# A vision tower on one core: rows of the first step made on chip, W0 folded on GpSimd, first relu ahead of later constants, pieces of the later groups at other steps

**Trace summary.** One profiled execution on the slowest core, in us unless ns is written; L12 is line 12 of the kernel. 1 busy time (PEld: TensorE's weight loads), 2 busy tenths in 40 slices (PEclk: granted clock), 3 DMA queues, 4 the chain that ended last, 5 costly groups with the idle time before them and its releaser, 6 DMA issues.

```text
span 842.4 us, 17522 instructions
## 1 busy us (share of the span) xinstructions
PE 827.7 (98%) x6732; PEld 784.2 (93%) x6732; DVE 654.2 (78%) x1123; ACT 565.8 (67%) x941; POOL 477.6 (57%) x723
## 2 busy tenths in 40 slices
PE   8999999999999999999999999999999999999997
PEld 8999999999999999999999999889999998899897
DVE  6777777877889778788889778688876978876566
ACT  2676776786786866776786676667766677645643
POOL 2556565567857566457655748556566754464233
PEclk9999999999999999999999999999999999999999
DMA  5101100100100101001010010010100100000000
GB/s 190 60 2 23 23 6 17 23 10 16 24 4 21 21 4 25 12 12 25 1 24 18 7 23 13 13 19 5 24 12 14 23 1 14 2 4 4 8 4 10
DMA packets 25285, 16.00 MB, mean 19 GB/s; under 512 B 22387, under 2 KB 24037, under 8 KB 24960
## 3 DMA queue, kind: packets, MB, share of 16 engines
q1 hardware_dynamic: 24974, 14.90, 7.4%
q10 hardware_dynamic: 242, 0.16, 0.1%
HBM read 11.68 MB, written 3.38 MB: 18 GB/s over the span
## 4 chain that ended last, share of the span: by engine, by line
PE 87%; DVE 7%; ACT 3%; issue 1%; DMA 1%; SPq 0%; DVEq 0%
PE ps L506 40%; PE ps L492 9%; PE ps L515 8%; PE ps L516 7%; PE ps L517 7%; PE ps L884 4%; PE ps L869 2%; PE ps L870 1%; PE ps L481 1%; DVE buf_r L1377 1%; PE ps L661 1%; PE ps L700 1%; PE ps L640 1%; PE ps L648 1%; DVE buf L1692 1%
## 5 line engine op out<-in xcount | busy, mean ns | idle before, releaser
L1151 POOL TENSOR_TENSOR buf<-buf,mean_a 128x300 f32<-128x300 f32 x510 | 382.5, 778 | 278.7 <-ACT buf L933 274.0
L506 PE MATMUL ps<-gcn_sb,buf 113*128 113x150 f32 x2736 | 388.9, 294 | 1.2 <-DVE buf_r L1377 1.0
L506 PEld LDWEIGHTS ps<-gcn_sb,buf 113*128 113x128 f32 x2736 | 358.9, 189 | 2.1 <-DVE buf_r L1377 1.6
L923 ACT ACTIVATE buf_r<-ps 128x450 fp32r<-128x450 f32 x342 | 185.5, 547 | 107.3 <-PE ps L506 107.3
L1377 DVE TENSOR_TENSOR buf_r<-ps,buf_r 128x450 fp32r<-128x450 f32 x342 | 209.2, 623 | 56.0 <-ACT buf_r L923 54.8
L933 ACT ACTIVATE buf<-ps,c,bn_t 128x900 f32<-128x900 f32 x171 | 188.3, 1101 | 87.7 <-PE ps L517 86.6
L1402 DVE TENSOR_REDUCE buf<-buf 128x12 f32<-128x900 f32 (+1 forms) x171 | 184.6, 1079 | 1.1 <-POOL buf L1151 0.9
L1382 DVE TENSOR_SCALAR buf<-ps 113x512 f32<-113x512 f32 x171 | 117.8, 689 | 84.4 <-PE ps L492 82.9
L515 PE MATMUL ps<-buf_r,w1g_h 128*128 128x450 f32 x342 | 144.0, 421 | 0.3 <-ACT buf L933 0.2
L517 PE MATMUL ps<-buf_r,w1g_l 128*128 128x450 f32 x342 | 125.7, 367 | 0.0
L516 PE MATMUL ps<-buf_r,w1g_h 128*128 128x450 f32 x342 | 125.6, 367 | 0.0
(11 more groups left out here) (181 smaller groups left out, 636.9 us busy)
## 6 DMA issues: line engine op xcount, KB each, us to landing
buf_g<-gx_rows SPq DMA_DIRECT2D x43, 63.3 KB
gx_rows<-gx_parts SPq DMA_DIRECT2D x21, 126.6 KB, 3.7
moe_sb<-moe SPq DMA_DIRECT2D x1, 2064.0 KB, 13.2
x_tile<-x SPq DMA_DIRECT2D x21, 84.4 KB, 3.6
buf_g<-gx_rows SPq DMA_DIRECT2D x42, 42.2 KB
tail_sb<-tail SPq DMA_DIRECT2D x1, 1397.5 KB, 8.5
buf_g<-gx_rows SPq DMA_DIRECT2D x43, 21.1 KB
gcn_sb<-gcn SPq DMA_DIRECT2D x1, 574.0 KB, 4.1
```

Source lines behind the costliest of these rows:

```text
L506: mm = pe.matmul(g_ps[:, v, at:at + 2 * V], h1[:, par, b, :], g("mix", BR)[:, b % 2 * 2 * V:(b % 2 + 1) * 2 * V], start=(k == 0), stop=(k ...
L923: act.activation(gh[:, par, v * HALF:(v + 1) * HALF], g_ps[:, v, :], ACT.Copy).then_inc(g_high, 1)
L1151: a = pool.tensor_tensor(split(h2w[:, par, :], SF)[:, cols, :], split(h2[:, par, :], SF)[:, cols, :], mean_a[:].rearrange("p (a v) -> p a ...
```

**Starting point.**

| | before |
|---|---|
| time, median of 3 runs (lowest to highest) | 844.36 us (843.96 to 844.51) |
| profiled execution: time, span | 844.2 us, 842.4 us |
| TensorE matmul busy | 827.7 us (98%) |
| TensorE weight load busy | 784.2 us (93%) |
| VectorE busy | 654.2 us (78%) |
| ScalarE busy | 565.8 us (67%) |
| GpSimd busy | 477.6 us (57%) |
| chain that ended last, by engine | TensorE 87%, VectorE 7%, ScalarE 3%, issue 1%, DMA 1% |

**Computes.**

```python
B, T, V = (32, 64, 75)
DIMS = [3, 128, 128, 64]
def _layer(x, A, W, b, g, be, m, v, relu):
    x = jnp.einsum('btvc,co->btvo', x, W)
    x = jnp.einsum('uv,btvo->btuo', A, x)
    x = x + b
    x = (x - m) * (g * jax.lax.rsqrt(v + EPS)) + be
    if relu:
        x = jax.nn.relu(x)
    return x
x = _layer(x, A, W0, b0, g0, be0, m0, v0, relu=True)
x = _layer(x, A, W1, b1, g1, be1, m1, v1, relu=True)
x = _layer(x, A, W2, b2, g2, be2, m2, v2, relu=False)
return x.mean(axis=2)
...
h = h + _L0_attn_ref(_layernorm(h, axis=-1), ...)   # mixer, MLP
...                                                 # attention, experts
```

**Modification.** For step 0, twelve small matmuls take the first 12 frames of x (given once more, each column six times, in the new constant `x_first`) to the 18 rows of products in PSUM; ScalarE and VectorE split them and write them into the row buffer. The first row loads leave these 12 frames out. The folding of W0 goes from VectorE to GpSimd, in single operations; its operands now lie in h2 and h2w. The memset of the row buffer is shared between GpSimd and VectorE. Both relus of step 0 stand ahead of the constants of layer 1 and 2 in their engines' order, and layer 0 of step 0 no longer waits for the loads or for `mean_a`. The last layer's weights are folded beside steps 40, 41 and 42. Many pieces of the second, third and last group change their step. The matmuls on the idle tile go from (22, 50, 64, 12) to (22, 28, 6).

Core of the diff; the dictionaries of the second and third group change in the manner of the last one, that of the first only in its line breaks.

```diff
-XR = len(PRODUCTS) * CIN + 3
+X0 = len(PRODUCTS) * CIN
+XR = X0 + 3
...
-WARM = (22, 50, 64, 12)
+WARM = (22, 28, 6)
...
 THIRD_TAIL = dict(
-    probs_1=0, copy_p1=1, values=2, divide=2, turn_y=4, copy_y=4, project=6, add_attention=7, rsqrt_3=7, residual=9,
-    scale_twice=12, turn_tokens=14, tokens_high=14, tokens_low=15, router=17, logits=17, first=24, second=28,
-    router_exp=45, gates=48)
+    probs_1=0, copy_p1=2, values=1, divide=0, turn_y=2, copy_y=3, project=7, add_attention=6, rsqrt_3=2, residual=5,
+    scale_twice=9, turn_tokens=13, tokens_high=14, tokens_low=14, router=18, logits=16, first=21, second=26,
+    router_exp=45, gates=51)
 
 
 LAST = dict(
-    last_layer=1, h_tokens=1, rsqrt_0=1, h_residual=2, x_rsqrt_0=2, normalise_0=4, x_norm_0=4, turn_0=6, scale_0=6,
-    mixer_in=7, copy_xc=7, convolve=7, silu_z=8, silu_xc=9, skip=9, turn_xc=10, copy_tok=10, running_sums=11, gate_y=11,
-    mixer_out=13, add_mixer=13, square_1=13, rsqrt_1=13, add_x=14, normalise_1=17, turn_1=19, scale_1=19, fc1_a=20,
-    fc1_b=21, gelu_a=21, gelu_b=21, fc2=25, add_mlp=24, square_2=24, rsqrt_2=24, x_rsqrt_2=25, normalise_2=28,
-    x_norm_2=28, turn_2=31, scale_2=31, qk_0=32, qk_1=32, rotate_0=32, rotate_1=33, fold=35, keys_a=35, keys_b=35,
-    make_values=36, copy_values=36, scores_0=38, scores_1=39, mask_0=39, mask_1=40, shift_0=41, shift_1=42, exp_0=45,
-    exp_1=45, probs_0=48, probs_1=48, copy_p0=48, copy_p1=48, values=50, divide=50, turn_y=52, copy_y=52, project=53,
-    add_attention=53, rsqrt_3=53, residual=54, scale_twice=56, turn_tokens=58, tokens_high=58, tokens_low=59,
-    router=61, logits=61, first=67, router_exp=67, second=69, gates=71)
+    last_layer=1, h_tokens=1, rsqrt_0=1, h_residual=1, x_rsqrt_0=1, normalise_0=4, x_norm_0=1, turn_0=6, scale_0=4,
+    mixer_in=7, copy_xc=6, convolve=6, silu_z=7, silu_xc=9, skip=11, turn_xc=10, copy_tok=11, running_sums=11,
+    gate_y=10, mixer_out=13, add_mixer=12, square_1=13, rsqrt_1=12, add_x=19, normalise_1=15, turn_1=19, scale_1=19,
+    fc1_a=20, fc1_b=21, gelu_a=21, gelu_b=21, fc2=23, add_mlp=24, square_2=24, rsqrt_2=24, x_rsqrt_2=28,
+    normalise_2=29, x_norm_2=29, turn_2=31, scale_2=31, qk_0=32, qk_1=32, rotate_0=29, rotate_1=31, fold=34,
+    keys_a=33, keys_b=36, make_values=35, copy_values=36, scores_0=39, scores_1=42, mask_0=39, mask_1=42,
+    shift_0=42, shift_1=43, exp_0=45, exp_1=45, probs_0=48, probs_1=48, copy_p0=46, copy_p1=48, values=50,
+    divide=48, turn_y=51, copy_y=51, project=53, add_attention=53, rsqrt_3=46, residual=55, scale_twice=56,
+    turn_tokens=58, tokens_high=58, tokens_low=58, router=62, logits=61, first=61, router_exp=65, second=69,
+    gates=72)
...
-GCN_PARTS = [("at", V), ("w0", C1), ("w0_less", C1), ("w0_more", C1), ("bn0", 2 * C1), ("part", 2),
+GCN_PARTS = [("at", V), ("x_first", SF * X0), ("w0", C1), ("w0_less", C1), ("w0_more", C1), ("bn0", 2 * C1), ("part", 2), ("x_part", 2),
              ("bn1", 5), ("bn2", 5 * C), ("a", V), ("mean_v", P), ("mix", 2 * 2 * V), ("w1", C1), ("w2", C), ("ident", P)]
 FIRST, REST_FROM = "w0", "bn1"
...
-        w0_p = sb("w0_p", [XR, 2, C1], BF16)
-        w0_t = sb("w0_t", [XR, C1])
         at = 2 * BLOCKS * C1
         h1 = buf_1[0:BR, 0:at].rearrange("v (b k c) -> v b k c", b=2, c=C1)
         h2, h2w = (buf_1[:, at + n * 4 * HALF:at + (n + 1) * 4 * HALF].rearrange("p (b n) -> p b n", b=2)
                    for n in range(2))
         sums = buf_1[:, at + 8 * HALF:at + 8 * HALF + SUMS]
+        x0_left = h2[0:X0, 0, :].rearrange("p (a n) -> p a n", a=2)
+        x0_high = h2[0:X0, 1, 0:HALF].bitcast(BF16).rearrange("p (a n) -> p a n", a=2)
+        w0s, w0_t = h2w[0:XR, 0, 0:C1], h2w[0:XR, 0, C1:3 * C1].rearrange("v (a c) -> v a c", a=2)
+        w0_p = h2w[0:XR, 1, 0:C1].bitcast(BF16).rearrange("v (a c) -> v a c", a=2)
         gh, gl = (buf_r[:, n * 4 * HALF:(n + 1) * 4 * HALF].rearrange("p (b n) -> p b n", b=2) for n in range(2))
         w1g_h = sb("w1g_h", [P, C1], F32R)
         w1g_l = sb("w1g_l", [P, C1], F32R)
         mean_a = sb("mean_a", [P, V])
-        w0s = sb("w0s", [XR, C1])
...
-        def load_rows(engine, part, half):
+        def load_rows(engine, part, half, skip=0):
 
             n, row = 3 - part, (0, 3, 5)[part] * CIN
-            engine.dma_start(gxr[row:row + n * CIN, half, :],
-                             gx_rows[part:part + 1, :, half * GF // 2:(half + 1) * GF // 2, :]
-                             .rearrange("p c f v -> p c (f v)").to_broadcast([n, CIN, GF // 2 * V])
+            engine.dma_start(gxr[row:row + n * CIN, half, skip * V:],
+                             gx_rows[part:part + 1, :, half * GF // 2 + skip:(half + 1) * GF // 2, :]
+                             .rearrange("p c f v -> p c (f v)").to_broadcast([n, CIN, (GF // 2 - skip) * V])
                              ).then_inc(rows_loaded[half], 16)
...
-                    sp.wait_ge(ones_ready, 1)
+                    sp.wait_ge(ones_ready, 2)
...
-                        load_rows(sp, part, half)
+                        load_rows(sp, part, half, SF if (j, half) == (0, 0) else 0)
...
-            def layer0(s, free=None):
+            def layer0(s, free=None, made=None):
                 half, k = divmod(s % STEPS, STEPS // 2)
                 for b in range(BLOCKS):
+                    if made is not None and b % (BLOCKS // 2) == 0:
+
+                        pe.wait_ge(made, 2 * b // BLOCKS + 1)
...
             gx_sums(0)
+            for f in range(SF):
+                half, n = divmod(f, SF // 2)
+                mm = pe.matmul(g_ps[0:X0, half, n * V:(n + 1) * V], g("x_first", V)[:, f * X0:(f + 1) * X0], g("at", V),
+                               start=True, stop=True)
+                if n == SF // 2 - 1:
+                    mm.then_inc(x0_summed, 1)
             keep_running(WARM[1])
+            pe.wait_ge(w0_ready, 1)
+            layer0(0, made=x0_ready)
             pe.wait_ge(gcn_rest_loaded, 16)
-            pe.matmul(ps[:, 0, 0:V], g("mean_v", V), g("a", V), start=True, stop=True).then_inc(mean_summed, 1)
-            pe.wait_ge(w0_ready, 1)
-            pe.wait_ge(first_stored, 16)
+            pe.matmul(ps[:, 5, 0:V], g("mean_v", V), g("a", V), start=True, stop=True).then_inc(mean_summed, 1)
             keep_running(WARM[2])
-            pe.wait_ge(mean_ready, 1)
-            pe.wait_ge(rows_loaded[0], LOADS)
-            layer0(0)
-            keep_running(WARM[3])
             pe.wait_ge(h1_ready[0], 1)
             pe.wait_ge(h1_ready[1], 1)
             mix(0)
+            pe.wait_ge(mean_ready, 1)
+            pe.wait_ge(rows_loaded[0], LOADS)
             layer0(1)
...
+            for half in range(2):
+                act.wait_ge(x0_summed, half + 1)
+                act.activation(x0_high[:, half, :], g_ps[0:X0, half, :], ACT.Copy).then_inc(x0_cast, 1)
             act.wait_ge(first_stored, 16)
-            act.wait_ge(ones_ready, 1)
-            load_rows(act, 1, 0)
+            act.wait_ge(ones_ready, 2)
+            load_rows(act, 1, 0, SF)
+            h1_relu(0, 0)
             rsqrt_guess(bn_t[:, 0, C1:])
             act.wait_ge(gcn_rest_loaded, 16)
             act.activation(w1g_h[:], g("w1"), ACT.Copy).then_inc(w1g_high, 1)
-            h1_relu(0, 0)
             g_copy(0, 0)
...
             pool.memset(idle[:], 0.0).then_inc(idle_ready, 1)
             pool.memset(w0_b[:], 0.0).then_inc(pad_rows, 1)
-            pool.memset(buf_g[:], TWO_ONES).then_inc(ones_ready, 1)
+            pool.memset(buf_g[:, 0:1200], TWO_ONES).then_inc(ones_ready, 1)
             pool.wait_ge(gcn_loaded, 16)
-            pool.tensor_tensor(w0s[:], g("w0", XR), g("w0_less", XR), ALU.subtract).then_inc(w0_moved, 1)
+            e, t, s = bn_e[0:XR, 0:C1], bn_t[0:XR, 0, 0:C1], bn_t[0:XR, 1, 0:C1]
+            part, high, left = g("part", XR), w0_p[:, 0, :], w0_t[:, 0, :]
+            link(pool.tensor_tensor(w0s[:], g("w0", XR), g("w0_less", XR), ALU.subtract))
+            link(pool.tensor_tensor(w0s[:], w0s[:], g("bn0", XR)[:, 0:C1], ALU.mult))
+            pool.wait_ge(guess_ready, 1)
+            link(pool.tensor_tensor(s, t, t, ALU.mult))
+            link(pool.tensor_tensor(s, s, e, ALU.mult))
+            link(pool.tensor_scalar(s, s, -0.5, 1.5, ALU.mult, ALU.add))
+            link(pool.tensor_tensor(s, s, t, ALU.mult))
+            link(pool.tensor_tensor(w0s[:], w0s[:], s, ALU.mult))
+            link(pool.tensor_tensor(w0s[:], w0s[:], g("w0_more", XR), ALU.add))
+            link(pool.tensor_copy(high, w0s[:]))
+            link(pool.tensor_tensor(left, high, part[:, 0:1].to_broadcast([XR, C1]), ALU.mult))
+            link(pool.tensor_tensor(left, left, w0s[:], ALU.add))
+            link(pool.tensor_copy(w0_p[:, 1, :], left))
+            link(pool.tensor_tensor(w0_t[:, 1, :], w0_p[:, 1, :], part[:, 1:2].to_broadcast([XR, C1]), ALU.mult))
+            pool.tensor_tensor(w0_b[0:XR, :], w0_t[:, 1, :], left, ALU.add).then_inc(w0_ready, 1)
...
```

(139 more changed lines are left out.)

**Forecast.** TensorE was taken to bound the kernel from about 19 us on, so savings at the start reach the end nearly whole. 844.4 - 1.9 (start) - 1.0 (moved pieces) = 841.5 us, 8 times in 10 within 839.3 to 843.8 us.

**Outcome.** The edit cost 0.68% of the run time.

The changed kernel takes 849.28 us, median of 7 runs (847.8 to 853.0), against 844.26 us before. The ratio is 1.0068, 95% interval 1.0052 to 1.0084: it is slower by 5 us, where 841.5 us was forecast. The profiled execution has a span of 847.1 us.

A forecast was written before the change was run, and what follows sets the result against it.

The forecast's parts named there:

- last-layer weights move into steps with slack: Folding of the last layer's weights, moved to other steps: claimed to fit into slack there, with no time put on it.
- 1.0 us credited to the moved pieces: Late in the kernel, moved pieces act on TensorE's waits (2.6 us idle of 725 to 760, 4.85 us later): 1.0 us saved.
- The way to slower that was named: Moved pieces make TensorE wait in a dozen places, 0.35 us each: 4.2 us against 1.9 saved, 846.7 us; slower 0.07.
- The third term, 1.9 us saved in the opening: At the start, step 0 skips x's DRAM round trip; second mix starts near 17.5 us instead of 19.38: 1.9 us saved.
- W0 at 11.5 us: In the opening, twelve GpSimd operations follow the guess of 5.5 us, 6 us with hand-overs: W0 ready at 11.5, before 9.26.
- layer 0 at 11.6: In the opening, layer 0 waits for W0 and starts near 11.6 us instead of 13.81 us, 2.2 us sooner.
- the rows of x at 10 to 11 us: In the opening, step 0's rows, made from PSUM by ScalarE and VectorE behind 24 small matmul passes, expected at 10 to 11 us.
- the second mix started at 18.84 us, not at 17.5 us: In the opening, the second mix, at 19.38 us before the change, was to start near 17.5 us.
- the 0.3 us that the constants on VectorE were to cost: In the opening, constants behind the first relu (3.1 us of VectorE work) push step 1's relu and low parts: some 0.3 us.

**Why the prediction was wrong.**

**Main cause.** The change is three changes that add: two of them cost 3.1 to 3.3 us each, and the third gains less than was forecast. Folding the last layer's weights beside steps 40 to 42 costs 3.3 us: with the fold in the opening the changed kernel took 846.02 instead of 849.28 us, and with the old places besides 842.96 instead of 846.14 us. The moved pieces cost 3.1 us: with the old places alone put back the changed kernel took 846.14 us, and with the fold in the opening besides 842.96 instead of 846.02 us; put alone into the kernel before, they cost 3.5 us (847.52 us). The new opening by itself is a gain: with both other parts undone the kernel took 842.96 us against 844.19 us, 1.2 us faster. The forecast had -1.9 us for the opening, -1.0 us for the pieces and nothing for the weights.

**The step that failed first: "last-layer weights move into steps with slack".** The prediction gave this part no price and looked at no row of these steps. VectorE was busy 78% of the span, but the slack of the share is not the slack of the place. Under a running GpSimd operation, VectorE's 128x64 operation on SBUF operands took 0.70 to 0.82 us, and 0.22 us with GpSimd idle. The first part of the fold, five such operations, took 3.4 us instead of 1.3 us. It stands ahead of the relu and of the low part, both of which TensorE needs within that step. TensorE waited 1.58 and 1.10 us, and fell back by 2.6 us in one jump. It never made that good: with the old places the distance to before stayed at 1.8 to 2.1 us from there to step 170. The kernel before had lost 0.5 us at the same step, behind a single 128x64 sum that took 0.79 us in the same place, and the kernel with the fold in the opening did not; 2.6 and 0.5 us are most of the 3.3 us. That row of the kernel before would have been the sign:

```profile
186.71 0.79 DVE L1671 TENSOR_TENSOR c_b<-c,tail_sb 128x64 f32<-128x64 f32 x1
```

The Trainium skill, "SBUF — State Buffer", section "Who interferes with whom", says that a VectorE instruction with two SBUF inputs contends with a GpSimd instruction that reads SBUF, while one with a single SBUF input outside certain modes does not. The trace agrees: the relu, which reads PSUM alone, took 0.68 to 0.69 us beside GpSimd and without it, a reduction of one operand took its 0.21 us beside a running multiply, and the last of the five operations, which began after GpSimd's had ended, took 0.23 us. That it is this contention which stretches the five operations by 2.1 us is read from durations; no run took GpSimd's multiply away.

**The second failed step: 1.0 us credited to the moved pieces.** The credit was taken from idle TensorE time of 725 to 842 us, a stretch that hardly changed: from 725 to 760 us TensorE was busy 32.06 us where it had been 32.40 us. No row was looked at for the stretches where the pieces went. There they cost 3.1 us instead. Between steps 149 and 160 TensorE ran as many matmuls as before (380 and 379) but idled 3.1 us instead of 0.4 us. The cause lies in the pieces of steps 152 to 159, where several links of two groups' chains were put into the same steps (token transposes, the router and its logits of one group, norm, projections and rotation of the next). With these alone put back, the moved pieces cost 0.4 us instead of 3.5 us (844.55 us instead of 847.52 us, against 844.19 and 844.05 us before). In that stretch, in the changed kernel, VectorE's operations on SBUF take two to three times their time beside GpSimd's weighting, and TensorE waits for the low part and for the tokens:

```profile
664.58 4.97 POOL L1187 TENSOR_TENSOR buf<-buf,mean_a 128x300 f32<-128x300 f32 x6
664.70 0.90 DVE L1335 TENSOR_TENSOR gx_rest<-gx_full,gx_parts 96x225 f32<-96x225 f32 x1
665.63 0.73 DVE L1339 CAST gx_parts<-gx_rest 96x225 bf16<-96x225 f32 x1
666.39 0.85 DVE L1341 TENSOR_TENSOR gx_parts<-gx_rest,gx_parts 96x225 bf16<-96x225 f32 x1
667.16 1.02 DVE L1471 TENSOR_TENSOR n_tok<-d_tok,row_t 128x256 f32<-128x256 f32 x1
...
670.37 2.32 PE L512 MATMUL ps<-gcn_sb,buf 113*128 113x150 f32 x16 [1.06 <-DVE buf_r L1394]
...
674.87 1.03 PE L764 MATMUL ps<-tail_sb,f_r 128*128 128x8 f32 x8 [0.94 <-DVE f_r L1589]
```

Before the change the first three of these four took 0.38, 0.27 and 0.39 us in this step; all three began between two weightings of GpSimd. Which of the two it is, the bunching of the chain or the timing against GpSimd, is not parted by a run: putting the eight steps back changes both.

**The way to slower that was named**, a dozen waits of TensorE of 0.35 us each through the moved pieces (4.2 us against the 1.9 us saved, 846.7 us), was right that these pieces make TensorE wait, and 4.2 us is not far from the 3.1 to 3.5 us that they cost. Its shape was wrong: with the moved pieces alone TensorE had eight waits of 0.6 to 1.4 us for VectorE, where the kernel before had three of 0.7 us. It left the weights out, so its total fell 2.6 us short, and slower had a chance of 0.07 only.

**The third term, 1.9 us saved in the opening**, was too large: 1.2 us by the medians, 0.5 us in the profile of the changed kernel. Its terms up to the first matmul held: W0 at 11.5 us forecast, 11.73 us measured; layer 0 at 11.6 forecast, 11.79 us measured; the rows of x at 10 to 11 us forecast, 10.60 us measured. What failed is that all work behind was priced at the full clock. In the profile TensorE stood at 1.2 GHz when layer 0 began: layer 0 took 1.11 us instead of 0.63 us, the first mix 3.30 us instead of 2.29 us, and the second mix started at 18.84 us, not at 17.5 us. These two make up 1.5 us, more than the whole difference; the 0.3 us that the constants on VectorE were to cost did not show (from the end of the first mix to the second it took 1.76 us, and 1.77 us before the change). With the opening alone, 5 of 11 runs took 841.5 to 841.7 us, 2.6 us under before, and the others 842.96 to 844.0 us. In a profile of the latter kind, TensorE waited 3.77 us for W0 and ran from 11 to 18 us at a granted clock of 0.51. The change took out idle-tile matmuls (22, 50, 64, 12 became 22, 28, 6) and put the twelve small products of the first frames, 24 matmuls in the trace, in their place; no run tells what each of the two does to the clock. The Trainium skill, "TensorE: Matmul & The Clock Gate", section "What's actually happening", has 1.2 GHz for a cold array and calls the ramp variable from run to run. The traces agree: the same 28 idle matmuls took 3.17 us in one profile and 1.74 us in another.

**What to carry to other kernels.**

Where TensorE bounds each step, ask for each operation that moves: what stands behind it on its engine in that step, does TensorE need that, and what runs on GpSimd at the time. A share of 78% says nothing on that; the duration of a like operation in the very place does. Subtract the start times of the same matmul, step by step, in two traces: here that parted a 5 us loss into its places at once. Where pieces have moved, count only between steps at which both kernels have run the same number of matmuls: at step 152 the changed kernel was level with the one before (-0.12 us) only because 2 us of its matmuls had moved behind that step, and counting from there made a loss of 2.9 us look like 5.2 us.

**What the runs showed of the hardware.**

A wait of TensorE can be followed by a lower clock, and then the time lost is more than the wait. With 36 idle matmuls in the opening, waits of 1.58 and 1.10 us at step 44 were followed by a granted clock of 0.57 over the next 3.8 us and by a mix of 3.44 us. In two other profiles with the same two waits (the changed kernel, and the one with the old places) the clock stayed at 1.00 and the mix took 2.32 us. The seven times of the changed kernel fit this: five at 847.8 to 849.3 us with a mean granted clock of 0.998 or 0.999, and two at 852.8 and 853.0 us with 0.992; where in these two the clock fell is not known. The kernel before, whose longest wait after the start is 0.9 us, spreads over 1.4 us in the 40 runs beside the experiments (843.56 to 844.92 us).

A VectorE operation on SBUF can take three times as long beside a running GpSimd operation as beside an idle one: 0.70 to 0.82 us against 0.22 us for 128x64 f32, and 0.90 against 0.38 us for 96x225 f32. It is not always VectorE that pays: in the kernel before, at 662.8 us, a 128x256 product took its 0.41 us beside GpSimd's weighting, and the three operations of the weighting took 2.69 us instead of 2.23 us.
